# A gated-delta block with attention on one core: the attention's end as a stream of its own, and other banks and buffers in the last batch

**Profile.** One profiled execution on the slowest core, in us unless ns is written; L12 is line 12 of the kernel. 1 busy time (PEld: TensorE's weight loads), 2 busy tenths in 40 slices (PEclk: granted clock), 3 DMA queues, 4 the chain that ended last, 5 costly groups with the idle time before them and its releaser, 6 DMA issues.

```text
span 704.7 us, 16786 instructions
## 1 busy us (share of the span) xinstructions
PE 593.0 (84%) x6322; PEld 339.9 (48%) x6352; DVE 543.2 (77%) x1546; ACT 416.1 (59%) x885; POOL 216.1 (31%) x255
## 2 busy tenths in 40 slices
PE   3686786889899988989899998898998987888874
PEld 2244444445455655456445554555554544344423
DVE  5677777799878968898899889987899679666702
ACT  3654734455876558647775678466866573455661
POOL 4261630544224423334233513261336110000100
PEclk9698889799999999999999999999999999689996
DMA  3000945000530154004600432025302440441000
...
DMA packets 24914, 35.07 MB, mean 50 GB/s; under 512 B 4857, under 2 KB 22265, under 8 KB 22521
## 3 DMA queue, kind: packets, MB, share of 16 engines
...
## 4 chain that ended last, share of the span: by engine, by line
PE 40%; DVE 26%; ACT 9%; DMA 9%; issue 9%; POOL 5%; SPq 2%; DVEq 0%; ACTq 0%; POOLq 0%
DVE mrow L1614 8%; PE ps L1166 7%; DMA qs<-consts_bf 7%; PE ps L863 5%; PE ps L1118 4%; PE ps L1149 3%; DVE qkf L1564 3%; PE ps L943 3%; PE ps L1152 3%; ACT pT L830 3%; PE ps L1120 2%; PE ps L858 2%; SPq L503 2%; ACT qM L688 2%; DMA scratch<-parts 2%
## 5 line engine op out<-in xcount | busy, mean ns | idle before, releaser
L1614 DVE TENSOR_REDUCE mrow<-ps 128x1 f32<-128x384 f32 (+3 forms) x352 | 221.5, 636 | 73.7 <-PE ps L1120 71.3
L830 ACT ACTIVATE pT<-ps 128x512 f32<-128x512 f32 (+1 forms) x352 | 185.1, 558 | 111.2 <-PE ps L1152 100.0
L1118 PE MATMUL ps<-ks,qs 72*128 72x128 bf16 (+2 forms) x384 | 101.6, 285 | 25.2 <-DVE mrow L1614 23.8
L1166 PE MATMUL ps<-pT,va 128*32 128x512 f32 (+3 forms) x1024 | 97.9, 459 | 7.2 <-ACT pT L830 6.6
L1120 PE MATMUL ps<-ks,qs 123*128 123x128 bf16 x512 | 92.3, 227 | 9.8 <-DMA qs<-consts_bf 7.8
L1152 PE MATMUL ps<-qs,ks 75*128 75x256 bf16 (+2 forms) x384 | 95.3, 279 | 0.0
L1149 PE MATMUL ps<-qs,ks 123*128 123x128 bf16 x512 | 90.4, 226 | 5.0 <-ACT pT L830 3.2
L596 POOL TENSOR_TENSOR spread<-state,cst 128x144 f32<-128x144 f32 x112 | 48.0, 449 | 122.9 <-DVE state L1468 88.3
L1118 PEld LDWEIGHTS ps<-ks,qs 72*128 72x128 bf16 x384 | 36.7, 98 | 94.6 <-DVE mrow L1614 85.1
L1149 PEld LDWEIGHTS ps<-qs,ks 123*128 123x128 bf16 x512 | 45.7, 99 | 65.3 <-ACT pT L830 35.2
L584 POOL TENSOR_TENSOR xe<-lpart,hot 96x1024 bf16<-96x1024 bf16 x32 | 60.3, 1893 | 37.2 <-DVE lpart L1425 37.2
(11 more groups left out here) (197 smaller groups left out, 1063.2 us busy)
## 6 DMA issues: line engine op xcount, KB each, us to landing
...
```

The lines of the kernel that those rows point to most:

```text
L830: act.activation(pT[:, c0:c0 + m, P_OFF[kt]:P_OFF[kt] + width], ps[:, score_banks(b)[n % len(score_banks(b))], 0:m * width].rearrange("p ( ...
L1118: pe.matmul(o[:, 0:qt * P], qs[0:K_MAX, f % RING, h, own_tile], ks[0:K_MAX, f % RING, h, 0:qt * P], start=True, stop=True, skip_group_chec ...
L1166: mm = pe.matmul(ps[q:q + QUAD, BK_PV, kt * P:T], va_columns(b, kt, g, i), pT[:, i, P_OFF[kt]:P_OFF[kt] + T - kt * P], start=(kt == 0 and ...
L1614: dve.tensor_reduce(mrow[:, qt, h0:h0 + m], ps[:, max_banks(b)[n % len(max_banks(b))], 0:m * width].rearrange("p (m k) -> p m k", k=width) ...
```

**Old kernel.**

| | us |
|---|---|
| median of 2 runs | 709.89 (706.45 to 713.32) |
| the profiled execution | 706.53 |
| its span | 704.7 |
| TensorE busy in the span | 593.0 (84%) |
| VectorE busy | 543.2 (77%) |
| ScalarE busy | 416.1 (59%) |
| GpSimd busy | 216.1 (31%) |

**Computes.**

```python
q, k, v = heads(_layernorm(x) @ qkv_w.T + qkv_b)      # 16 heads of 8, rope on q and k
p = softmax(causal(q @ k.T / sqrt(8)))
x = x + (p @ v) @ proj_w.T + proj_b
out = x + _layernorm(x) @ sign(weight)
```

**Change tried.**

1. `cT`, `ctxt` and `xkT` get buffers of their own. An exponential of a batch's group 0 now waits for the previous batch's group 3 `values` of the same kt, not for `ffn_attn`.
2. The end of attention becomes a sixth stream, `end`, with the letter e, on TensorE and ScalarE; on VectorE it stays in `attn`. In batches 0 to 5 it keeps bank 7, and the next batch's first `values` still waits for `out_ready`. Batch 6's end moves to bank 2 (`BK_Y`); batch 7's first `values` waits only for batch 6's `oT`.
3. Last batch: the maxima have three banks, not four (bank 2 is the end's). The scores keep three banks for groups 0 and 1 and have five from block 22 on; each block is issued two, then four blocks further ahead of its exponential, as the banks allow. Groups 1 and 3 put their probabilities in buffers of the recurrence (`am`, `dec`, `qM`), groups 0 and 2 in `pT`, so an exponential waits for the `values` of two groups before. Groups 2 and 3 accumulate in bank 4 (`BK_MAX`), groups 0 and 1 in bank 7.
4. Last batch's end: VectorE, not ScalarE, copies the first half to `oT` (semaphore `ot_first`). Each half is turned for all four token tiles by itself, in banks 2 and 7, so neither round waits for the other's division.
5. All five order strings are new. Away from attention's ends most steps keep their place.

The diff, cut to its core (of the strings one line each way):

```diff
 PE_ORDER = (
-    "sxssssssssssssssmssssssssssssssssmsssssssmssmsmsmsssssmmsssssssssssssmsssmsmssmsssssssssssssssmssxsxxsxm"
...
+    "sxssssssmssssssssssssssssssmsssssssssssssmssmsmsmsssssmmsssssssssssssmsssmsmssmsssssssssssssssssxsxmxxsx"
...
-        cT = pT[:, 0, 0:T]
-        ctxt = pT[:, 1, 0:T].rearrange("p (c d) -> p c d", d=D)
-        xkT = pT[:, 2, 0:T]
+        cT = sb("cT", [P, T])
+        ctxt = sb("ctxt", [P, C, D])
+        xkT = sb("xkT", [P, T])
...
-            return (BK_MAX,) if b < B - 1 else (BK_MAX, BK_E, BK_G, BK_Y)
+            return (BK_MAX,) if b < B - 1 else (BK_MAX, BK_E, BK_G)
+
+        def score_bank(b, n):
+            if b < B - 1:
+                return BK_SC[n % 2]
+            if n < 2 * NE:
+                return (BK_SC + (BK_MID,))[n % 3]
+            return (BK_SC + (BK_MID, BK_E, BK_G))[n % 5]
+
...
+        def values_bank(b, g):
+            return BK_MAX if b == B - 1 and g >= 2 else BK_PV
...
+        def end_bank(b):
+            return BK_Y if b == B - 2 else BK_PV
...
+        def context_bank(b, cc):
+            return BK_Y if b == B - 1 and cc == 0 else end_bank(b)
...
+        def scores_issued(b, n):
+            if b < B - 1 or n == 4 * NE - 1:
+                return min(n + 2, 4 * NE)
+            return min(n + (3 if n < 2 * NE - 2 else 5), 4 * NE)
...
+        def probs(b, g, kt):
+            width = T - kt * P
+            if b < B - 1 or g % 2 == 0:
+                return pT[:, :, P_OFF[kt]:P_OFF[kt] + width]
+            if kt == 0:
+                return am.rearrange("p s h j t -> p (s h j t)").rearrange("p (m n) -> p m n", n=width)
+            if kt == 1:
+                return dec.rearrange("p s h t -> p (s h t)")[:, 0:4 * width].rearrange("p (m n) -> p m n", n=width)
...
-                        if g >= 1:
+                        if b == B - 1 and g >= 1:
+                            if g >= 2:
+                                act.wait_ge(pv_ps, b * 16 + 4 * (g - 2) + kt + 1)
+                        elif g >= 1:
                             act.wait_ge(pv_ps, b * 16 + 4 * (g - 1) + kt + 1)
-                        elif k == 0 and b > 0:
-                            act.wait_ge(ffn_attn, b)
+                        elif b > 0:
+                            act.wait_ge(pv_ps, (b - 1) * 16 + 12 + kt + 1)
                         act.wait_ge(sc_ps, b * 4 * NE + n + 1)
-                        act.activation(pT[:, c0:c0 + m, P_OFF[kt]:P_OFF[kt] + width],
-                                       ps[:, score_banks(b)[n % len(score_banks(b))], 0:m * width].rearrange("p (m n) -> p m n", n=width),
+                        act.activation(probs(b, g, kt)[:, c0:c0 + m, :],
...
                                        ACT.Exp, scale=SCALE).then_inc(probs_ready, 1)
                         if g == 2 and k == 2:
                             yield
+                            if b == B - 1:
+                                continue
...
-                act.activation(oT[:, 1, :], ps[:, BK_PV, :], ACT.Copy).then_inc(ot_ready, 1)
+                if b == B - 1:
+                    act.wait_ge(ctx_ps, b * 2)
+                act.activation(oT[:, 1, :], ps[:, values_bank(b, 3), :], ACT.Copy).then_inc(ot_ready, 1)
+
+            def end(b):
                 yield
                 act.wait_ge(ct_ps, b + 1)
-                act.activation(cT, ps[:, BK_PV, :], ACT.Copy).then_inc(ct_ready, 1)
+                act.activation(cT[:, :], ps[:, end_bank(b), :], ACT.Copy).then_inc(ct_ready, 1)
...
-                    banks = score_banks(b)
-                    if n >= len(banks):
-                        pe.wait_ge(probs_ready, b * 4 * NE + n + 1 - len(banks))
-                    elif n >= len(BK_SC):
-                        pe.wait_ge(va_ready, B)
-                    elif b > 0:
+                    left = bank_left_by(b, n)
+                    if left is not None:
+                        pe.wait_ge(probs_ready, b * 4 * NE + left + 1)
+                    elif n < len(BK_SC) and b > 0:
                         pe.wait_ge(probs_ready, b * 4 * NE + n + 1 - len(BK_SC))
...
                     if kt == 0 and g == 0:
-                        if b > 0:
+                        if b == B - 1:
+                            pe.wait_ge(ot_ready, b * 2)
+                        elif b > 0:
                             pe.wait_ge(out_ready, b)
-                    elif kt == 0 and g == 2:
+                    elif kt == 0 and g == 2 and b < B - 1:
                         pe.wait_ge(ot_ready, b * 2 + 1)
...
-                        scores(n + 1)
+                        for ahead in range(issued, scores_issued(b, n)):
+                            scores(ahead)
+                        issued = scores_issued(b, n)
...
+            def end(b):
                 for cc in range(2):
                     yield
-                    if cc == 0:
-                        pe.wait_ge(ot_ready, b * 2 + 2)
+                    if b == B - 1:
+                        if cc == 0:
+                            pe.wait_ge(ot_first, 1)
+                            pe.wait_ge(out_ready, b)
+                        else:
+                            pe.wait_ge(ot_ready, b * 2 + 1)
+                        for c in range(C):
+                            mm = pe.transpose(ps[:, context_bank(b, cc), c * P:(c + 1) * P], oT[:, cc, c * P:(c + 1) * P], ident)
                     else:
-                        pe.wait_ge(ctx_ready, b * 2 + 1)
...
+                        if cc == 0:
+                            pe.wait_ge(ot_ready, b * 2 + 2)
+                            if b == B - 2:
+                                pe.wait_ge(y_free, B * 4)
+                        else:
+                            pe.wait_ge(ctx_ready, b * 2 + 1)
...
+                    if b == B - 1 and cc == 0:
+                        dve.wait_ge(pv_ps, b * 16 + 8)
+                        dve.wait_ge(ctx_ps, b * 2)
+                        dve.tensor_copy(oT[:, 0, :], ps[:, BK_PV, :]).then_inc(ot_first, 1)
                     dve.wait_ge(ctx_ps, b * 2 + cc + 1)
...
+                    cv = ps[:, context_bank(b, cc), :].rearrange("p (n r) -> p n r", r=QUAD)[:, :, 0:2 * VW].rearrange(
...
-                        heads = ctxt[:, 2 * cc:2 * cc + 2, :].rearrange("p c (g k e) -> p (c g) k e", k=2, e=4 * DA)
+                        if b == B - 1:
+                            heads = ctxt[:, :, 8 * DA * cc:8 * DA * cc + 8 * DA].rearrange("p c (k e) -> p c k e", k=2)
+                        else:
+                            heads = ctxt[:, 2 * cc:2 * cc + 2, :].rearrange("p c (g k e) -> p (c g) k e", k=2, e=4 * DA)
```

112 lines of the change are left out of this document (58 added, 54 removed).

**Predicted.** The last 60 us were taken as the bound, a chain where ScalarE and TensorE wait for each other; the middle hides gains. 4.0 + 5.0 + 1.6 + 0 = 10.6 us off 706.5 gives 695.9, range 687 to 708.

**After the run.** The kernel now needs 2.8% less time.

The changed kernel takes 688.98 us (median of 11 runs, 684.10 to 693.02); the kernel before, run beside it, takes 710.44 (10 runs). The ratio is 0.9715, 95% interval 0.9666 to 0.9763: faster by 2.9%. The profiled execution took 685.98 us, its span 684.2. That is 20.5 us less than the 706.53 of before, against the 10.6 of the prediction's sum.

A forecast was written before the change was run, and what follows sets the result against it.

The forecast's parts named there:

- the likeliest case: Whole kernel: tail gains, middle even, 695.9 us, own range 692 to 702, chance 0.52; sign: batch 6's copy near 646.
- rival C: Middle: it gains too, by TensorE keeping its clock or a microsecond per boundary; 8 us more, 688; chance 0.15.
- Batch 7's groups 0 and 1: Start of batch 7: exponentials free from 646.6 us, up to 9 us gained, nearly all hidden behind set 15's maxima.
- Set 15's maxima: VectorE after batch 6's oT copy: 2.5 us moved away, 0.7 idle added; split about 663.0, mT 663.6 instead of 666.58.
- The landing: mT's rows before group 2: 3.34 us from DMA issue to scores, which come 4.0 us earlier; bounds 1.1 to 4.6.
- Groups 2 and 3: Batch 7's last groups: 12.1 us instead of 17.1, 5.0 less, by two probability sets and scores four blocks ahead; TensorE bounds.
- Rival B: Groups 2 and 3 gain nothing as values waiting for exponentials hold the scores behind; 5.0 us stay, 700.9; chance 0.12.
- the tail's three terms: Last 60 us: gains of 4.0 to group 2's scores, 5.0 in groups 2 and 3, 1.6 at the end; bounds 692.9 to 705.4.
- The last end: Batch 7's end: first division done beside the oT copy, 1.6 us gained, bounds 0 and 2, rest as before.
- The middle: Boundaries of batches 1 to 6: few exponentials move and full TensorE hides it; 0, bounds 8 us gained, 18 lost.
- Rival A: Groups 2 and 3: TensorE's clock falls to half, 12.1 us become 18, 5.9 us back, 701.8; chance 0.10.
- Rival D: Boundaries: ends held up behind the next batch's exponentials, about 3 us each, six lose 18, 713.9; chance 0.11.

The follow-up runs named there:

- e8: Changed kernel with batch 6's attention statistics and output step ahead of the split of set 15's maxima on VectorE, as before: 691.7 us, ratio 0.972.
- e6: Changed kernel with the last batch's scores in three banks and issued one ahead, as before; two probability sets stay: 697.0 us, ratio 0.979.
- e5: Changed kernel with one set of probabilities in the last batch, banks and early issue of scores kept: 684.8 us, ratio 0.963.
- e1: Changed kernel with the old order strings up to batch 5's end; buffers, banks and waits of the change kept: 692.3 us, ratio 0.979.
- e2: Changed kernel with the old order strings up to batch 6's last oT copy; buffers, banks and waits kept: 698.8 us, ratio 0.988.
- e3: Changed kernel with the next batch's scores and exponentials put behind the end's last step at batches 1 to 6's boundaries: 702.2 us, ratio 0.993.
- e4: Changed kernel with two idle matmuls ahead of each maxima block of set 14 and the last three of set 13: 690.1 us, ratio 0.975.

**Why the prediction was right, and where not.**

The time, 689.0 us, lies in the range (687 to 708), but outside the likeliest case's own range of 692 to 702. The sum had 10.6 us and the kernel gained about twice that: the range holds only because it reaches down to rival C's 688, and what the runs show is a part of the forecast and a part of C. By its own sign, batch 6's copy within 4 us of 646, the likeliest case failed: the copy came at 638.27.

*Batch 7's groups 0 and 1, nearly all hidden.* Right: the first exponential starts 3.8 us after the oT copy, and what is late is the split.

*Set 15's maxima, split at 17.0 us.* The price of what was moved was right (2.5 us forecast; VectorE is busy 15.22 us from the copy to the split, before 17.56), but I set 0.7 us of idle time against it that did not come: VectorE is idle 0.87 of those 16.09 us, before 1.24 of 18.80. e8 shows how it would have gone the other way.

*The landing.* Right: 0.6 us to mT, 3.33 from the DMAs' issue to the score, as for set 13 in the kernel before. That set 15 had lost 1.1 us more to TensorE's row was also right: in e6, with the old depth, it lost that again. The whole term is 4.9 us and not 4.0.

*Groups 2 and 3.* 11.8 against 12.1, and TensorE is the bound, as said. But the reason was half wrong: I credited two things, and e5 shows that with the depth in place the second set of probabilities does nothing. Rival B, no gain at 17.1 us, is nearly what e6 is (16.5). The bounds given for the tail's three terms add up to 13.1 us (4.6, 6.5 and 2), so to 693.4 and not to the 692.9 of the text; the 12.8 measured lie just inside.

*The last end.* 1.6 us was right up to the copy of cT. The other 0.9 is the projection behind it, which this time ran before the clock fell, 1.16 us against 2.08. That "the rest of the end is as before" left the clock out: in most profiles the end took 12.1 us, 3.9 less than before, and more than half of that goes with the clock.

*The middle.* This is the step that failed: "I take 0". It is worth 5.2 us at batch 5's end. The argument was that a full TensorE hides three or four exponentials. It was not full enough for that: in batch 4 it stood idle 6.8 of 74.3 us before, and 5.2 of 72.6 in the changed kernel. e1 and e2 say that the dropped wait and the buffers alone are indeed worth nothing, but that the rows built around them gain, and nearly all of it in batch 4 (4.0 us) and batch 5 (0.9). Which of the moved steps do it stays open: e3, which was to tell, lost its time in batches 4 and 5 too, but with longer ends and a half clock that the changed kernel did not have. Rival C named both arms, "the boundaries might each give a microsecond" and the fall at 604 us. The first is shown in its sum, not in its even spread. The second is a matter of the execution: the first profiles differed by 10 us of half clock, the same program by 24, and the 17 us that C priced at about 6 are worth 4.3 at 0.25 us each.

*Rival A and the clock.* In the twelve profiles with the new tail the clock was 1.00 through groups 2 and 3. Nearest to A came e8, where it fell at 661.3 us, after TensorE had waited 1.88 us for the split, and was back at 664.7; the first score came 0.7 us late, and the groups themselves lost nothing (11.80). The Trainium skill's "TensorE: Matmul & The Clock Gate", section "A second HAM failure mode: psum-queue depth-cycling", has small idles while banks are cycled make the clock swing. The trace does not bear it out: in e6, with three banks, TensorE idles 4.2 of 16.5 us and keeps 1.00. With five banks it keeps 1.00 too, but it is hardly idle there (0.02 of 11.80 us), so that stage puts the rule to no test.

*Rival D.* Did not come: in the first profile, the output of batches 0 to 5 is done 17.3 to 26.2 us after the last oT copy, before 17.2 to 26.9, and in no batch does it take over 0.5 us longer.

So of the 20.5 us by which the two profiled executions differ, 12.8 are the tail (4.9, 5.3 and 2.6), 4.4 the middle up to batch 5, and 3.3 batch 6, most of that last the clock. What stays open: which of the moved steps give the middle's gain, why TensorE's clock falls near 600 us in most executions and not in all, and whether the new rows make it fall less often or for a shorter time. Nine profiles with batch 6's new rows (without e3 and e4, where its steps were others) have 0 to 24 us at half clock in it, mean 11; three with the old ones have 17, 17 and 24.
